# A transformer layer on eight cores: Wq loaded as plain f32 on another queue, product stores on ScalarE's, squares moved, output pieces in turns

### What does this kernel compute?

```python
def attention(x, Wq, bq, Wk, bk, Wv, bv):         # 32 heads of q, one head of k and v
    q = einsum('bsD,Ddh->bsdh', x, Wq) + bq        # Wq: 4096 x 128 x 32
    k = (einsum('bsD,Ddh->bsdh', x, Wk) + bk)[..., 0]
    v = (einsum('bsD,Ddh->bsdh', x, Wv) + bv)[..., 0]
    scores = einsum('bsdh,bse->bsde', q, k) / sqrt(128)   # per token: 128 x 128, summed over heads
    o = einsum('bsde,bse->bsd', softmax(scores), v)
    return broadcast_to(o[..., None], o.shape + (32,)).reshape(x.shape)

def ffn(x, base_W, base_b, router_W, router_b, A, B, expert_map):
    base = einsum('btd,od->bto', x, base_W) + base_b      # 4096 x 4096
    w = gate of softmax(x @ router_W.T + router_b), its top 8 of 15, added up by expert
    return base + 2.0 * einsum('bter,eor->bto', (x @ A) * w, B)

x = layernorm(x + attention(x))
x = layernorm(x + ffn(x))                                  # x: 2 x 8192 x 4096, f32
```

### What does the change do?

Wq is loaded without a cast, as 128 pieces of 1,024 f32 where it was 64 pieces of 2,048 bf16, issued from SyncE's queue after the second W buffer of block 2 has landed; VectorE sums f32 pieces. GpSimd's queue keeps the W blocks, in a row. The stores of z are issued by ScalarE, each one unit after its eviction. During QKV 56 pieces are squared and 8 during attention, beside tiles 1, 2, 3 and 5. Pieces of y of the first two tiles share the two freed places of `xT` in turns, pieces 0 and 1 of a tile in one place, 2 and 3 in the other. Four more updates of x go behind the first gates of the router. Points at which VectorE adds to and sums W blocks are set anew.

```diff
-NQP = 64
+NQP = 128
-W_BEFORE = {2: 4, 3: 10, 4: 18, 5: 32, 6: 44}
-WR_AFTER = {2: 9, 3: 19, 4: 28, 5: 38, 6: 54}
-KV_BEFORE = {44: 0, 50: 1}
+DIAG_AT = {0: 2, 15: 3, 41: 4, 67: 5, 93: 6}
+SUM_AT = {4 * q + first: (h, q) for h, first in ((2, 4), (3, 28), (4, 50), (5, 76), (6, 102))
+          for q in range(4)}
-SQ_QKV = [3, 2] * 8
+SQ_QKV = [4, 3] * 8
 NSQQ = sum(SQ_QKV)
-SQ_TILES = range(1, 13)
-NSQ = 4 * T
-GATE_SUM = {6: 0, 8: 1, 10: 2, 12: 3}
+SQ_TILES = [1, 2, 3, 5]
+GATE_SUM = {8: 0, 10: 1, 12: 2, 14: 3}
+LAGU = 6
...
-        place(regQ, *[(f"wqs{i}", 2048, BF16) for i in range(4)])
+        place(regQ, *[(f"wqs{i}", 1024, F32) for i in range(4)])
...
-        yp = []
+        yp, prior = [], []
         for t in range(T):
+            at_ = [t, t, t - 2, t - 2] if t >= 2 else [0, 0, 1, 1]
             yp.append([nc.alloc_sbuf_tensor_at(
                 f"y{t}_{q}", [128, 1024], F32,
-                offset=base0 + (t if q < 2 or t < 2 else t - 2) * 8192 + (q % 2) * 4096).ap()
-                for q in range(4)])
+                offset=base0 + at_[q] * 8192 + (q % 2) * 4096).ap() for q in range(4)])
+            if t == 0:
+                prior.append([None] * 4)
+            elif t == 1:
+                prior.append([0, 1, 2, 3])
+            else:
+                first = {2: 4, 3: 6}.get(t, 4 * t - 8)
+                prior.append([None, None, first, first + 1])
...
             def _(g):
...
-                for i in range(NQP):
-                    for h in W_BEFORE:
-                        if W_BEFORE[h] == i:
-                            load_w(h)
-                    if i in KV_BEFORE:
-                        load_kv(KV_BEFORE[i])
-                    if i >= 4:
-                        g.wait_ge(s_wqr.h, i - 3)
-                    c, half = i // 2, i % 2
-                    r_wq.issue(g, m[f"wqs{i % 4}"], wq_d[c, :, half * 2048:half * 2048 + 2048])
+                load_w(2)
+                load_w(3)
+                load_w(4)
+                load_w(5)
+                load_kv(0)
+                load_kv(1)
+                load_w(6)
                 load_w(7)
...
             def _(sy):
...
-                for k in range(A0):
-                    store_z(k)
-                for k in range(A0, ATT * T):
-                    store_z(k)
+                for j in range(4):
+                    w_landed(sy, 2, j)
+                for i in range(NQP):
+                    c, q = i // 4, i % 4
+                    if i >= 4:
+                        sy.wait_ge(s_wqr.h, i - 3)
+                    r_wq.issue(sy, m[f"wqs{i % 4}"], wq_d[c, :, q * 1024:q * 1024 + 1024])
...
             def _(sc):
+                def store_z(k):
+                    h, t = UNITS[k]
+                    sc.wait_ge(s_ge.h, k + 1)
+                    ring, n = (r_za, NZA) if k < KZ else (r_zb, NZB)
+                    ring.issue(sc, z_d[t * 128:t * 128 + 128, h * HW:h * HW + HW],
+                               m[f"zo{k % n}"])
...
                     s_ge.inc(sc.activation(m[f"zo{k % n}"], pF[k % 2][:, 0:HW], AF.Copy))
+                    if k >= 1:
+                        store_z(k - 1)
...
                     for q in range(3):
-                        if q == 2:
-                            r_y.landed(sc, 4 * (t - 2 if t >= 2 else t))
+                        if prior[t][q] is not None:
+                            r_y.landed(sc, prior[t][q])
+                        if (t, q) == (0, 2):
+                            sc.wait_ge(s_gd.h, UIDX[(15, 1)] - NEV + 1)
...
                 for i in range(NQP):
-                    c, half = i // 2, i % 2
-                    for h in W_BEFORE:
-                        if W_BEFORE[h] == i:
-                            diag(h)
+                    c, q = i // 4, i % 4
+                    if i in DIAG_AT:
+                        diag(DIAG_AT[i])
                     r_wq.landed(v, i)
                     src = m[f"wqs{i % 4}"].rearrange("p (d h) -> p d h", h=32)
-                    s_wqr.inc(v.reduce_sum(wqk[:, c, 64 * half:64 * half + 64], src, axis=AX.X))
-                    for h in WR_AFTER:
-                        if i - WR_AFTER[h] in (0, 2, 4, 6):
-                            sum_ws(h, ((i - WR_AFTER[h]) // 2,))
+                    s_wqr.inc(v.reduce_sum(wqk[:, c, 32 * q:32 * q + 32], src, axis=AX.X))
+                    if i in SUM_AT:
+                        sum_ws(SUM_AT[i][0], (SUM_AT[i][1],))
...
-                for t in range(3, LAGR):
+                for t in range(3, LAGU):
                     update(t)
...
-                    r_y.landed(v, 4 * (t - 2 if t >= 2 else t) + 1)
+                    if prior[t][3] is not None:
+                        r_y.landed(v, prior[t][3])
...
-                    if t + LAGR < T:
-                        update(t + LAGR)
+                    if t + LAGU < T:
+                        update(t + LAGU)
```

More of the change, by code:

```diff
@@ L386, in _ @@
                                     [[1024, 128], [256, 4], [36, 4], [1, 4]]), src[:, :, x]))
-                    n = 2 * (a - SQ_TILES[0])
                     if a in SQ_TILES:
-                        row_xw(n)
+                        row_xw(2 * SQ_TILES.index(a))
                     if a >= 1:
@@ L392, in _ @@
                     if a in SQ_TILES:
-                        row_xw(n + 1)
+                        row_xw(2 * SQ_TILES.index(a) + 1)
                     if a >= 1:
@@ L465, in store_y @@
                     r_y.issue(sy, y_d[t * 128:t * 128 + 128, q * 1024:q * 1024 + 1024], yp[t][q])
-                k2 = UIDX[(13, LAGR)]
-                for k in range(RT * T, k2):
-                    store_z(k)
                 sy.wait_ge(s_hte.h, T)
@@ L475, in _ @@
                         load_z(t, q)
-                for k in range(k2, NEV):
-                    store_z(k)
                 for k in range(NEV - NZB, NEV):
@@ L785, in _ @@
                     evict_z(k)
+                store_z(NEV - 1)
                 def deviations(t):
```

### What did one profiled run look like?

One profiled execution on the slowest core, in us unless ns is written; L12 is line 12 of the kernel. 1 busy time (PEld: TensorE's weight loads), 2 busy tenths in 40 slices (PEclk: granted clock), 3 DMA queues, 4 the chain that ended last, 5 costly groups with the idle time before them and its releaser, 6 DMA issues.

```text
span 1366.5 us, 29162 instructions; the slowest of 8 cores (1353.1 to 1366.5 us)
## 1 busy us (share of the span) xinstructions
PE 1216.6 (89%) x10752; PEld 961.4 (70%) x10768; DVE 780.8 (57%) x1502; ACT 548.2 (40%) x856; POOL 161.1 (12%) x323
## 2 busy tenths in 40 slices
PE   2199799999999779999799697999999999699995
PEld 1088588888888757677566475676788798467774
DVE  2240045677845944348858578587788751255554
ACT  0011011111111026578577485787711111467776
POOL 4000011101111212301112011111110000000000
PEclk9999999999999979999989899899999999889998
DMA  9899999999999999936644656445447035468787
GB/s 119 78 161 163 171 175 170 147 167 160 172 167 170 167 151 141 146 65 93 108 83 70 117 93 114 71 79 104 80 87 130 8 68 137 138 203 264 260 250 254
DMA packets 96860, 187.86 MB, mean 137 GB/s; under 512 B 15824, under 2 KB 46800, under 8 KB 94416
## 3 DMA queue, kind: packets, MB, share of 16 engines
q0 software_dynamic: 44160, 122.82, 58.7%
q1 hardware_dynamic: 52560, 63.17, 15.7%
HBM read 260.52 MB, written 48.24 MB: 226 GB/s over the span
## 4 chain that ended last, share of the span: by engine, by line
PE 47%; DMA 18%; DVE 14%; another core or an unknown queue 8%; issue 8%; ACT 2%; POOL 1%; DVEq 0%; ACTq 0%; POOLq 0%; SPq 0%
PE pF L509 29%; DMA wqs<-wq 12%; DVE wqk L881 4%; PE pS L565 4%; DMA xw<-xr 4%; DVE wr L845 3%; PE pS L591 3%; PE pN L612 2%; DVE xT L1032 2%; PE pN L574 2%; DMA w<-wt 2%; PE pS L650 1%; PE pS L550 1%; PE pS L548 1%
## 5 line engine op out<-in xcount | busy, mean ns | idle before, releaser
L509 PE MATMUL pF<-w,xT 128*128 128x256 bf16 x8192 | 945.6, 276 | 68.5 <-DMA w<-wt 59.1
L509 PEld LDWEIGHTS pF<-w,xT 128*128 128x128 bf16 x8192 | 798.6, 99 | 203.3 <-issue 102.5
L729 ACT ACTIVATE p<-pS 128x1024 bf16<-128x1024 f32 x256 | 248.0, 1021 | 83.5 <-PE pS L591 83.5
L698 ACT ACTIVATE zo<-pF 128x256 bf16<-128x256 f32 x224 | 86.2, 385 | 454.7 <-PE pF L509 454.7
L881 DVE TENSOR_REDUCE wqk<-wqs 128x64 bf16<-128x2048 bf16 x64 | 144.0, 2279 | 178.2 <-DMA wqs<-wq 178.2
L845 DVE TENSOR_REDUCE wr<-w 128x64 bf16<-128x2048 bf16 x52 | 189.6, 3656 | 20.2 <-DMA w<-wt 19.7
L997 DVE SCALAR_TENSOR_TENSOR xr<-xr,ob 128x1024 bf16<-128x1024 bf16 x64 | 76.4, 1223 | 11.0 <-DMA xr<-xr 10.5
L591 PE MATMUL pS<-qx,kx 32*128 32x512 bf16 x512 | 53.4, 391 | 31.2 <-ACT p L729 31.2
L804 ACT ACTIVATE jk<-zu 128x2048 bf16<-128x2048 bf16 x32 | 61.1, 1910 | 42.2 <-DVE zu L1112 28.2
L565 PE MATMUL pS<-wqk,xT 128*128 128x257 bf16 x512 | 60.5, 281 | 16.3 <-DVE wqk L881 16.3
L311 POOL DMA_DIRECT2D w<-wt x64 | 34.1, 546 | 306.5 <-PE pF L509 187.3
(11 more groups left out here) (121 smaller groups left out, 735.2 us busy)
## 6 DMA issues: line engine op xcount, KB each, us to landing
w<-wt POOLq DMA_DIRECT2D x64, 512.0 KB, 13.8
wqs<-wq POOLq DMA_DIRECT2D x64, 512.0 KB, 11.4
y<-y SPq DMA_DIRECT2D x64, 512.0 KB, 6.3
xT<-xt POOLq DMA_DIRECT2D x16, 1024.0 KB, 104.6
xr<-xr POOLq DMA_DIRECT2D x64, 256.0 KB, 5.6
z<-zo SPq DMA_DIRECT2D x224, 64.0 KB, 7.4
zu<-z SPq DMA_DIRECT2D x48, 256.0 KB, 6.2
xs<-xr POOLq DMA_DIRECT2D x40, 256.0 KB, 5.8
```

The source lines that it names most:

```text
L509: ins = te.matmul(pF[k % 2][:, 0:HW], xT[:, t, c, :], W[h % 2][:, c, :], start=(i == 0), stop=(close and i == NCH - 1))
L698: s_ge.inc(sc.activation(m[f"zo{k % n}"], pF[k % 2][:, 0:HW], AF.Copy))
L729: s_ex.inc(sc.activation(m[f"p{Q % 2 * 2 + half}"], pS[half], AF.Exp, scale=SCALE_Q))
```

### How fast was the old version?

| | before |
|---|---|
| median of 3 runs (lowest to highest) | 1363.48 us (1357.58 to 1449.21) |
| profiled execution: its time | 1368.05 us |
| profiled execution: span of its slowest core | 1366.5 us (cores 1353.1 to 1366.5) |
| TensorE matmul, busy | 1216.6 us (89%) |
| VectorE, busy | 780.8 us (57%) |
| ScalarE, busy | 548.2 us (40%) |
| GpSimd's DMA queue: MB, share of 16 engines' span | 122.82, 58.7% |
| SyncE's DMA queue: MB, share | 63.17, 15.7% |
| HBM read, written | 260.52 MB, 48.24 MB |

### What did the forecast say?

Full DMA and nearly full TensorE were taken to bound 170 to 480 us. Terms -6 - 40 + 15 - 9 - 1 = -41 us from near 1366; from the median, some lost to new waits, 1327 us, 8 in 10 between 1298 and 1356.

### Did it help?

Slower: a run takes 1.7% more time than it did.

| | before | after |
|---|---|---|
| median | 1363.08 us | 1385.67 us |
| ratio of the times, 95% interval | | 1.0171 (1.0122 to 1.0220) |
| span of the slowest core in the profile | 1366.5 us | 1382.5 us |
| QKV starts at (median of the eight cores) | 483.9 us | 521.9 us |
| from the start of QKV to the first scores | 87.3 us | 86.9 us |

The changed kernel is slower by 1.7%, some 23 us. Some executions of any kernel here are several per cent longer at a lower granted clock (one of the four behind this median took 1473.29 us); the medians include them, the ratios and their intervals do not. The last five rows are medians over the eight cores of one profiled execution, read from the starts of TensorE's lines. The stage in which Wq is loaded and summed takes 38 us longer; attention gives 14.5 us back and the last pass 7.8 us. The other two move by 0.4 and 1.1 us.

The account below looks back on a forecast made before the run.

Parts of the forecast that it names:

- a faster Wq can give back at most 16.3 us: Wq stage, 170 to 480 us: TensorE's passes end 16.3 us before Wq's last sum; 6 us off, between nothing and 16.
- the late start: Wq stage: plain Wq load starts later, behind W2; no size of its own, within the 6 us off this stage.
- The way to the other side: Wq stage: f32 pieces fall behind W loads, Wq ends 50 us later; about 1380 us; slower by over 2%: 0.09.
- W block 7: QKV: W7's load (2.1 MB, 14.5 us) leaves this stage, as GpSimd's queue no longer holds Wq.
- The squares: Attention: fewer squares behind W loads, minus 40 us; QKV pieces delay the first exponentials, plus 15.
- The output pieces: Last pass: pieces in turns take two store waits, 3.89 and 5.42 us, off the chain: minus 9 us.
- TensorE nearly full: Wq stage, 170 to 480 us: TensorE busy 301 of 310 us, beside full DMA engines (share 1.03).
- Two rivals: Wq stage, follow-up explanations of the loss: two queues in each other's way; VectorE's reading of f32; no chances given.

### Why was the prediction wrong?

**The outcome and its cause.** A gain of some 36 us was forecast (1327 us, 1298 to 1356), and the kernel became 1.7% slower (1.0122 to 1.0220), 1385.67 us. The main cause: as f32, the four staging buffers of Wq hold half as many elements, so only half as many bytes are read ahead, and the DMA engines, which bound this stage, are no longer kept full while VectorE is busy summing. Four runs show it, in all of which the rest of the change stays. With Wq loaded as before the time was 0.990 of before, so the way in which Wq is loaded is the loss. With plain f32 pieces in GpSimd's queue, in the old order and with the old start, it was 1.0175. With pieces of the same 1,024 elements cast to bf16 in four buffers it was 1.0166. With the same bf16 pieces in eight buffers, as many bytes ahead as ever, it was 0.995. In the windows of 10 us from 200 to 470 us in which VectorE was full, the mean share of the DMA engines over all cores was 1.02 before, 0.83 in the changed kernel, 0.86 with four small bf16 buffers and 1.00 with eight. In the changed kernel itself more f32 buffers were not run, as it has no room for them.

**The step that failed.** It was the sentence that a faster Wq can give back at most 16.3 us and that the stage would gain 6, "between nothing and 16". It priced the load by the bytes it reads, and that part held: in the stretch from 200 to 470 us the cast pieces and W blocks of the kernel before took 93.6% of the engines for 38.90 MB written, 77.8 MB read, and SyncE's queue in the changed kernel 59.5% for 50.56 MB read, mostly Wq, so they read at 308 and 315 GB/s while they were at it. But it took a full DMA as given. DMA was full beside a full VectorE because 4 MB of reads were ahead; in a stretch where VectorE sums W blocks as well and takes 2.1 MB of Wq per 8.1 us, 260 GB/s, it uses less than the engines deliver, and what is already issued is what keeps them at work. With 2 MB ahead their share falls to 0.83 there. The median start of QKV moved from 483.9 to 521.9 us: +38 where -6 was forecast. Two smaller parts of that are the late start (12 us, below) and the smaller pieces: as bf16 in eight buffers, with as much ahead as before, they still brought QKV to 492.2 us, where 64 pieces with the rest of the change brought it to 476.5.

The way to the other side was named, f32 pieces "only 512 KB each and four in flight" that share the engines with W loads and fall behind, with about 1380 us. Its time was close and its pieces and buffers are the right ones, but it put the delay down to the sharing and not to how little is ahead. It was given no chance of its own: slower by over 2% had 9%, and 1380 us lies within 2%, which had 31%. The profile had what was needed to weigh it: VectorE busy for 206 of 310 us in that stage, in long full stretches, and one stock of buffers between it and the DMA.

**The late start.** That Wq starts later, behind block 2, was said and not priced. Started when x has landed, the kernel took 1.0095 of before where the change takes 1.0171: some 10 us, and QKV started 12 us earlier. Since the f32 pieces without the late start, in GpSimd's queue, already cost as much as the whole change (1.0175), the two do not simply add up: loading Wq on a queue of its own gives something back. It does so behind this stage. QKV started at 510.0 us from GpSimd's queue and at 510.1 from SyncE's with the early start; from the first to the last scores it was 407.0 us and 400.6, and TensorE's wait for the first exponentials was shorter (26.7 and 20.7 us on the slowest cores). That W block 7 is then loaded during this stage (issued at 441 us in the changed kernel) and no longer after it would explain that, as the prediction had it, but no run shows it alone.

**The squares.** The mechanism was right: 40 us off attention and 15 us onto its start were forecast, 25 us net. Put back alone, the squares made the kernel slower by 1.0% (1.0271 against 1.0171), so their move gains some 14 us. One wait of 18.9 us at the first exponentials stands where three of about 10 us were; the start costs more than forecast. With attention 14.5 us shorter in all, and that wait within it, an estimate is that some 33 us of the 40 came from the stalls.

**The output pieces.** The two store waits on the chain, 3.89 and 5.42 us, were to go: -9 us forecast. From the first direct unit to the end a core takes 205.8 us where it took 213.6, 7.8 us less, so the size held. The mechanism did not: the chain still waits 9.59 us for a store, as long as both before. What went is the work between the two stores, the second tile's squares and normalization (1181.39 to 1191.10 us on the chain before), and TensorE's one long wait for VectorE to apply a correction fell from 14.4 to 6.6 us (medians of the cores), as much as the whole gain. That the output pieces did it is likely, but no run puts them back alone.

**The stage is bound by DMA, not by TensorE.** The prediction called TensorE nearly full there and priced only what the stage could gain. TensorE's 301 of 310 us was no floor under the stage: with Wq late, TensorE lost 28.2 us more on diagonals behind Wq pieces in VectorE's order and still waited 25.6 us for the last sum.

**Two rivals that the runs rule out.** The queue that issues Wq made no difference that shows in this stage: f32 pieces without the late start brought QKV to 510.0 us from GpSimd's queue and to 510.1 from SyncE's. The Trainium skill, page "DMA: Bandwidth & Descriptors", section "Issuing engines are not separate DMA queues", says that transfers end up on the same 16 engines whichever engine issues them. The two starts agree with it, and in the changed kernel, with Wq on SyncE's queue, the shares of all queues from 200 to 470 us add up to 0.96 of the 16 engines. VectorE's reading of f32 made no difference either: a sum over 1,024 elements took 1,216 ns as f32 and 1,213 ns as bf16. The Trainium skill, page "VectorE: DVE Perf Modes", section "The perf-mode tier table (the rule you actually need)", lists `tensor_reduce` at its lowest rate, 1x, for bf16 and for f32 alike. The two times agree with it.

### What carries over to other kernels?

When a load changes its type, count the bytes that are in flight, not only those that move: the same memory holds half as many f32 as bf16, and a stage whose DMA share is 1.0 beside a consumer that works in bursts is kept there by what has been issued ahead. If a stage is bound by DMA, look for windows in which the consumer is full and see whether DMA is full in them too; a share that drops there asks for more bytes ahead: twice the buffers brought QKV from 515.6 to 492.2 us here, while f32 pieces brought it to 510 us from either queue. Of a change with several parts, one run with the suspected part put back shows what the rest is worth: here the rest was a gain of 1.0% (0.990 of before).

### What did the runs show of the hardware that was not expected?

A ScalarE that issues stores can be held by the issue itself. While x was still landing, after the change, four issues in a row of a 64 KB store on ScalarE took 10.51, 5.34, 5.72 and 5.11 us, where the issues before took 0.33 us (ScalarE's queue in the timeline: start us, us, line, operation, count):

```profile
128.45 0.33 ACTq L51 DMA_DIRECT2D z<-zo  x1
...
131.94 10.51 ACTq L51 DMA_DIRECT2D z<-zo  x1
...
142.62 5.34 ACTq L51 DMA_DIRECT2D z<-zo  x1
...
148.14 5.72 ACTq L51 DMA_DIRECT2D z<-zo  x1
...
154.03 5.11 ACTq L51 DMA_DIRECT2D z<-zo  x1
```

Stores issued between 100 and 150 us took 41.4 us to land (median), beside engines at a share of 1.02 to 1.03, and TensorE waited 8.4 us in all for evictions behind those issues. Full engines alone do not explain it: from 90 to 120 us the share was 1.02 as well, and each issue took 0.33 or 0.34 us. What holds the issue is open. With Wq put back the same issues took up to 8.90 us, and the kernel was still faster than before, so they are not what made it slower.

The cast cost the DMA engines little: what a load takes of them followed the bytes read, 308 GB/s with the cast in pieces of 2,048 elements and 315 without it. The size of the pieces counted more: with the cast in pieces of 1,024 elements it was 292 GB/s (37.79 MB written with 96.0% of the engines in 270 us).
